# A DeepFM kernel whose sixteen blocks of 32 samples are all worked singly, with three gathers made of single-row DMAs

**Profiler page.** One profiled execution on the slowest core, in us unless ns is written; L12 is line 12 of the kernel. 1 busy time (PEld: TensorE's weight loads), 2 busy tenths in 40 slices (PEclk: granted clock), 3 DMA queues, 4 the chain that ended last, 5 costly groups with the idle time before them and its releaser, 6 DMA issues.

```text
span 141.7 us, 5559 instructions
## 1 busy us (share of the span) xinstructions
PE 108.3 (76%) x2260; PEld 100.2 (71%) x2260; DVE 37.8 (27%) x192; ACT 26.4 (19%) x114; POOL 96.9 (68%) x106
## 2 busy tenths in 40 slices
PE   0003796384399999982879998999999889998982
PEld 0003786284399998981879988989898787877871
DVE  0551000000041400000054203353426243625331
ACT  0000400000009132000044332131323131312221
POOL 0577777777777777787777777777787777777300
PEclk9999999969959999999699999999999999999999
DMA  3999993222111101111101111111111111121100
GB/s 75 281 353 395 360 347 52 17 12 14 15 19 14 18 13 19 15 15 15 14 12 19 17 15 19 17 20 19 19 19 19 17 16 19 19 24 14 14 5 0
DMA packets 7209, 8.45 MB, mean 60 GB/s; under 512 B 3024, under 2 KB 5297, under 8 KB 7183
## 3 DMA queue, kind: packets, MB, share of 16 engines
q10 hardware_dynamic: 2921, 6.23, 13.1%
q0 software_dynamic: 3264, 1.73, 10.8%
q1 hardware_dynamic: 998, 0.14, 1.3%
HBM read 8.09 MB, written 0.00 MB: 57 GB/s over the span
## 4 chain that ended last, share of the span: by engine, by line
POOL 66%; issue 22%; DMA 5%; PE 3%; DVE 1%; POOLq 1%; ACT 1%; DVEq 0%
POOL quad_rows L244 61%; POOL pair_rows L244 5%; DMA quad_rows<-table,row_id 3%; DMA slot<-slots 2%; PE ps L524 1%; POOLq L76 1%; PE ps L510 1%; PE ps L536 0%; DVE h_t L400 0%; DVE h_t L411 0%; ACT r L644 0%; ACT r L636 0%; ACT probs L649 0%; PE ps_row L558 0%; DVE r L416 0%
## 5 line engine op out<-in xcount | busy, mean ns | idle before, releaser
L244 POOL DMA_INDIRECT quad_rows<-table,row_id x94 | 89.0, 947 | 28.7 <-issue 28.7
L424 PE MATMUL ps<-x_t,w_sb 128*128 128x128 f32 (+1 forms) x224 | 37.2, 338 | 26.5 <-DVE x_t L295 13.5
L424 PEld LDWEIGHTS ps<-x_t,w_sb 128*128 128x128 f32 (+1 forms) x224 | 34.9, 247 | 28.6 <-issue 23.4
L510 PE MATMUL ps<-w_sb,x_t 128*32 128x128 f32 (+1 forms) x896 | 30.1, 274 | 1.8 <-DVE x_t L358 1.8
L510 PEld LDWEIGHTS ps<-w_sb,x_t 128*32 128x32 f32 (+1 forms) x896 | 23.8, 110 | 3.5 <-DVE x_t L358 3.1
L424 PE MATMUL ps<-h,w_sb 128*128 128x128 f32 x160 | 18.5, 275 | 0.0
L424 PEld LDWEIGHTS ps<-h,w_sb 128*128 128x128 f32 x160 | 18.2, 192 | 0.0
L524 PE MATMUL ps<-w_sb,h_t 128*32 128x128 f32 x512 | 15.6, 274 | 2.5 <-DVE h_t L400 2.5
L524 PEld LDWEIGHTS ps<-w_sb,h_t 128*32 128x32 f32 x512 | 13.5, 110 | 4.7 <-DVE h_t L400 4.7
L295 DVE STREAM_TRANSPOSE x_t<-quad_rows 128x128 f32<-128x128 f32 x12 | 3.7, 312 | 48.7 <-DMA quad_rows<-table,row_id 48.6
L244 POOL DMA_INDIRECT pair_rows<-table,row_id x8 | 7.7, 964 | 6.7 <-DVE row_id L283 4.5
(11 more groups left out here) (71 smaller groups left out, 67.9 us busy)
## 6 DMA issues: line engine op xcount, KB each, us to landing
w_sb<-w ACTq DMA_DIRECT2D x7, 512.0 KB, 9.1
quad_rows<-table SPq DMA_DIRECT2D x224, 0.1 KB
w_sb<-w ACTq DMA_DIRECT2D x2, 1024.0 KB, 13.0
quad_rows<-table,row_id POOLq DMA_INDIRECT x94, 2.8
quad_rows<-table ACTq DMA_DIRECT2D x32, 0.1 KB
w_sb<-w ACTq DMA_DIRECT2D x1, 312.0 KB
pair_rows<-table,row_id POOLq DMA_INDIRECT x8, 3.7
slot<-slots SPq DMA_DIRECT2D x1, 78.0 KB, 4.3
```

The lines of the kernel that those rows point to most:

```text
L244: pool.indirect_dma_start(out=dst, out_offset=None, in_=table, in_offset=bass.IndirectOffsetOnAxis(ap=row_id[:, at:at + 1], axis=0),).then ...
L424: return nc.tensor.matmul(ps_, w[0:rhs.shape[0], k, m * P:m * P + P], rhs, start=start, stop=stop, skip_group_check=True)
L510: mm = nc.tensor.matmul(in_quarter(tail_l0[half], j), x_t[0:rows_, k, tail_cols[n]], quarter(w0_sb[0:rows_, k, :], j)[:, some], start=(i = ...
```

**Old kernel.**

- time, median of 3 runs: 143.45 us (143.24 to 144.63)
- time of the profiled execution: 143.55 us
- span of the profiled execution: 141.7 us, mean granted clock 0.964
- PE busy: 108.3 us (76%)
- POOL busy: 96.9 us (68%)
- DVE busy: 37.8 us (27%)
- ACT busy: 26.4 us (19%)
- chain that ended last: POOL 66%, issue 22%, DMA 5%, PE 3%

**Computes.**

```python
emb = emb_tables[f_idx, x_sparse]            # 512 samples, 26 features, 32 numbers each
lin = lin_tables[f_idx, x_sparse]
linear_logit = lin.sum(axis=1)
s = emb.sum(axis=1)
fm_logit = 0.5 * ((s * s).sum(axis=-1) - (emb * emb).sum(axis=(1, 2)))
h = jnp.concatenate([emb.reshape(512, 26 * 32), x_dense], axis=1)   # 832 + 13 columns
h = relu(h @ W0 + b0)                        # 1024
h = relu(h @ W1 + b1)                        # 512
h = relu(h @ W2 + b2)                        # 256
return sigmoid(linear_logit + fm_logit + (h @ Wout + bout)[:, 0])
```

**Patch.** All sixteen blocks are worked in the way of the tails; the two groups and their buffers are gone. Three quads, the fifth of blocks 7, 11 and 15, come as single-row DMAs: 300 issued by SyncE and 84 by ScalarE, of these 24 ahead of its first relu and then six behind the sigmoid of each of the first ten blocks. GpSimd issues 101 gathers, and a pair's gather now stands one block ahead of its use. The first piece of the slots has 14 columns in place of 26, and the weights' DMAs are issued once it has landed. Layer 0's PSUM is doubled (one set for each of two blocks), and the first slice of the next block's layer 0 is laid ahead of layer 1. Gathers of a block wait until the block four before it has been transposed. In the diff tail_l0_slices becomes l0_slices, and so on; names aside, the layers' matmuls are those of the tails.

```diff
-GROUPS = [range(0, 4), range(4, 8)]
-TAILS = range(8, 16)
+BLOCKS = 16
+RING = 4
 QUARTERS = P // BLOCK
-BY_ROW = ((0, 14), (0, 15))
-ACT_ROWS = 32
+BY_ROW = ((4, 7), (4, 11), (4, 15))
+ACT_EARLY = 24
+ACT_PER_BLOCK = 6
+ACT_BLOCKS = 10
...
+def gather_order():
+
+    order = [(TAIL_SLICE, 0)]
+    for b in range(BLOCKS):
+        if b % 2 == 1 and b != BLOCKS - 1:
+            order.append((TAIL_SLICE, b // 2 + 1))
+        order += [(q, b) for q in range(QUADS) if (q, b) not in BY_ROW]
+    return order
...
         def fetch_rows(queue, engine, singles):
             queue.wait_ge(first_bytes_ready, 1)
-            for first in range(singles[0], singles[-1] + 1, LOADED):
+            for first in range(singles.start, singles.stop, LOADED):
                 _, at = nc.values_load_multi_w_load_instructions(
-                    first_byte[0:1, first:first + LOADED], engines=[engine], min_val=0,
+                    first_byte[0:1, first:min(first + LOADED, singles.stop)], engines=[engine], min_val=0,
                     max_val=(rows - 1) * ROW_BYTES,
                     skip_runtime_bounds_check_because="VectorE has clamped these rows into the table")
...
         def _(sp):
-            for n, some in enumerate((slice(0, FIRST), slice(FIRST, GATHERS))):
-                sp.dma_start(slot[:, :, some], slots[:, :, some]).then_inc(slot_loaded[n], 16)
+            sp.dma_start(slot[:, :, 0:FIRST], slots[:, :, 0:FIRST]).then_inc(slot_loaded[0], 16)
             sp.dma_start(single_slot[:], single_slots).then_inc(single_slot_loaded, 16)
-            fetch_rows(sp, mybir.EngineType.SP, range(ACT_ROWS, SINGLES))
+            sp.dma_start(slot[:, :, FIRST:GATHERS], slots[:, :, FIRST:GATHERS]).then_inc(slot_loaded[1], 16)
+            fetch_rows(sp, mybir.EngineType.SP, range(P))
+            fetch_rows(sp, mybir.EngineType.SP, range(P + ACT_EARLY + ACT_BLOCKS * ACT_PER_BLOCK, SINGLES))
...
-            for g, blocks in enumerate(GROUPS):
-                if g < 2:
-                    pool.wait_ge(ids_ready, g + 1)
-                for pair in range(blocks[0] // 2, blocks[-1] // 2 + 1):
-                    gather(gathered[g][TAIL_SLICE], pair_rows[:, pair, :], pair_column(g, pair))
-                for q in range(QUADS):
-                    for b in blocks:
-                        gather(gathered[g][q], quad_rows[:, q, b, :], quad_column(g, q, b))
-            for n, b in enumerate(TAILS):
-                if n % 2 == 0:
-                    gather(tail_pairs[n // 2], pair_rows[:, b // 2, :], tail_pair_column(b // 2))
-                for q in range(QUADS):
-                    if (q, b) in BY_ROW:
-                        continue
-                    gather(tail_gathered[n][q], quad_rows[:, q, b, :], tail_column(q, b))
+            pool.wait_ge(ids_ready, 1)
+            for at, (k, b) in enumerate(gather_order()):
+                if at == FIRST:
+                    pool.wait_ge(ids_ready, 2)
+                if k == TAIL_SLICE:
+                    gather(pair_gathered[b], pair_rows[:, b, :], at)
+                else:
+                    if k == 0 and b >= RING:
+                        pool.wait_ge(x_ready[b - RING], SLICES)
+                    gather(gathered[b % RING][k], quad_rows[:, k, b, :], at)
...
             row_ids(0, slice(0, FIRST))
-            row_ids(1, slice(FIRST, GATHERS))
...
+            row_ids(1, slice(FIRST, GATHERS))
...
+            def turn_quads(n, quads):
...
+                        before = sum((q, b) not in BY_ROW for b in range(n % RING, n, RING))
+                        dve.wait_ge(gathered[n % RING][q], before * 16 + 16)
...
+                    if n % 2 == 0 and n + 2 < BLOCKS:
+                        turn_pair(n + 2)
+                    turn_quads(n + 1, [0])
...
+            l0_slices(0, range(SLICES))
+            for n in range(BLOCKS):
+                more = n + 1 < BLOCKS
+                l1_bias(n)
+                if more:
+                    l0_slices(n + 1, [0])
+                l1_all(n)
+                if more:
+                    l0_slices(n + 1, [1, 2])
+                sum_features(n)
+                l2_all(n)
+                if more:
+                    l0_slices(n + 1, [3])
+                logits(n)
+                if more:
+                    l0_slices(n + 1, [4, 5, 6])
 
...
+            act.wait_ge(slot_loaded[0], 16)
             act.dma_start(x_t[PAIR:TAIL, TAIL_SLICE, :], dense_t).then_inc(dense_loaded, 16)
             act.dma_start(w0_sb[0:TAIL, TAIL_SLICE, :], w0[QUADS * P:IN, :]).then_inc(w0_loaded[TAIL_SLICE], 16)
             act.dma_start(col[:], columns).then_inc(col_loaded, 16)
...
             for k in range(QUADS):
                 act.dma_start(w0_sb[:, k, :], w0[k * P:k * P + P, :]).then_inc(w0_loaded[k], 16)
+            act.wait_ge(zeroed, 3)
+            act.dma_start(bias_row[0:1, :], bias).then_inc(bias_loaded, 16)
+            act.dma_start(out_weight[:], out_weights).then_inc(out_weight_loaded, 16)
...
-            act.dma_start(out_weight[:], tail_out).then_inc(tail_out_loaded, 16)
-            act.wait_ge(zeroed, 3)
-            act.dma_start(bias_row[0:1, :], tail_bias).then_inc(tail_bias_loaded, 16)
             act.wait_ge(warm_set, 1)
             nc.scalar.activation(warm[:], warm[:], ACT.Sigmoid)
-            fetch_rows(act, mybir.EngineType.Activation, range(ACT_ROWS))
+            fetch_rows(act, mybir.EngineType.Activation, range(P, P + ACT_EARLY))
             act.wait_ge(col_loaded, 16)
-            for g in range(len(GROUPS)):
-                activate_group(g)
-
-            for n, b in enumerate(TAILS):
+            for n in range(BLOCKS):
                 for part_ in range(2):
-                    act.wait_ge(tail_l0_done, 2 * n + part_ + 1)
+                    act.wait_ge(l0_done, 2 * n + part_ + 1)
...
+                if n < ACT_BLOCKS:
+                    mine = P + ACT_EARLY + n * ACT_PER_BLOCK
+                    fetch_rows(act, mybir.EngineType.Activation, range(mine, mine + ACT_PER_BLOCK))
```

More of the change, by code:

```diff
@@ L19, with deepfm @@
 ORDER = [TAIL_SLICE] + list(range(QUADS))
-GROUPS = [range(0, 4), range(4, 8)]
-TAILS = range(8, 16)
+BLOCKS = 16
+RING = 4
 QUARTERS = P // BLOCK
-BY_ROW = ((0, 14), (0, 15))
-ACT_ROWS = 32
+BY_ROW = ((4, 7), (4, 11), (4, 15))
+ACT_EARLY = 24
+ACT_PER_BLOCK = 6
+ACT_BLOCKS = 10
 LOADED = 16
[L28 to L50, removed]
+def gather_order():
[5 more added lines that the diff above has]
+    return order
+def deepfm(nc, table, slots, single_slots, w0, w1, w2, dense_t, columns, bias, out_weights, out):
     rows, ROW = table.shape
@@ L65, in deepfm @@
     ROW_BYTES = 4 * ROW
-    FIRST = pair_column(1, GROUPS[1][0] // 2)
+    FIRST = 2 * QUADS + 2
     M1, M2, M3 = H1 // P, H2 // P, H3 // P
[L68 to L73, removed]
+    assert BATCH == BLOCKS * BLOCK and D == BLOCK and QUADS * P + TAIL == IN and H3 == 2 * P
+    BOUT, SEL = 0, 1
     COLUMNS = columns.shape[1]
@@ L119, in deepfm @@
         out_weight = sb("out_weight", [P, H3 // QUARTERS])
[L120 to L125, removed]
+        r1 = sb("r1", [P, BLOCKS, H1 // QUARTERS])
+        r2 = sb("r2", [P, BLOCKS, H2 // QUARTERS])
+        h1_t = sb("h1_t", [P, BLOCKS, M1, BLOCK])
+        h2_t = sb("h2_t", [P, BLOCKS, M2, BLOCK])
+        r3 = sb("r3", [P, BLOCKS, H3 // QUARTERS])
+        dnn = sb("dnn", [P, BLOCKS])
         s_sq = sb("s_sq", [P, BATCH])
@@ L144, in deepfm @@
         warm_set = sem("warm_set")
-        weight_set = sem("weight_set")
         id_step = sem("id_step")
         ids_ready = sem("ids_ready")
-        gathered = [[sem(f"gathered{g}_{k}") for k in range(SLICES)] for g in range(len(GROUPS))]
-        x_ready = sem("x_ready")
+        stored = sem("stored")
+        weight_set = sem("weight_set")
+        zeroed = sem("zeroed")
+        one_set = sem("one_set")
+        bias_loaded = sem("bias_loaded")
+        out_weight_loaded = sem("out_weight_loaded")
+        pair_gathered = [sem(f"pair_gathered{n}") for n in range(BLOCKS // 2)]
+        gathered = [[sem(f"gathered{b}_{q}") for q in range(QUADS)] for b in range(RING)]
+        x_ready = [sem(f"x_ready{b}") for b in range(BLOCKS)]
         l0_done = sem("l0_done")
-        h1_ready = sem("h1_ready")
+        r1_ready = sem("r1_ready")
+        h1_t_ready = sem("h1_t_ready")
         l1_done = sem("l1_done")
-        h2_ready = sem("h2_ready")
+        r2_ready = sem("r2_ready")
+        h2_t_ready = sem("h2_t_ready")
         l2_done = sem("l2_done")
-        h3_ready = sem("h3_ready")
+        dnn_ready = sem("dnn_ready")
+        emb_step = sem("emb_step")
+        emb_ready = sem("emb_ready")
         squares_ready = sem("squares_ready")
-        emb_step = sem("emb_step")
-        emb_sum_ready = sem("emb_sum_ready")
         lin_ready = sem("lin_ready")
+        pair_part_ready = sem("pair_part_ready")
         part_ready = sem("part_ready")
-        pair_part_ready = sem("pair_part_ready")
         part_full = sem("part_full")
```

(240 more changed lines are left out.)

163 lines of the change are left out of this document (7 added, 156 removed).

**Effect.** The edit cost 16.0% of the run time.

| | before | after |
|---|---|---|
| time, median of six runs each | 143.54 us | 166.51 us |
| ratio, 95% interval | | 1.160 (1.156 to 1.164) |
| span of the profiled execution | 141.7 us | 163.9 us |
| mean granted clock of TensorE | 0.964 | 0.906 |

The change makes the kernel 16% slower. These are lines of the page of the kernel after: the slices of TensorE and GpSimd, the granted clock, and the chain that ended last.

A forecast was written before the change was run, and what follows sets the result against it. GpSimd's gathers (last sigmoid near 138.1 us, time about 141.5) and the block chain with ScalarE's fetches (last sigmoid at 138) were to end nearly together; with a little added, 141.9 us, between 140.3 and 145.2.

The forecast's parts named there:

- One gather fewer and an earlier start: GpSimd's gathers: one fewer saves 1.25 us, and the first comes 0.7 us earlier (an estimate).
- the case that GpSimd bounds: GpSimd's gathers still set the end: last sigmoid near 138.1 us in place of 140.0, time about 141.5 us.
- Single blocks, where the data is there: Chain behind the gathers: a block takes 6.43 us sigmoid to sigmoid, below the 8 us of its gathers' issue.
- Six fetches cost 2.3 us: ScalarE between sigmoid and next relu, ten blocks: six fetches cost 2.3 us, relu about 1.2 us later, block 7.6 us.
- First term: ScalarE's queue time for the fetches behind a sigmoid: 0.39 us each, 2.3 us for six, relu about 1.2 us later.
- Second term: TensorE's lower clock after its wait for the late relu; the prediction gave it no time.
- the fetches' traffic: Rival in the filled-wait experiments: traffic slows layer 1, which stays at 3.0 to 3.6 us at clock 1.00; no chance given.
- The strongest way to slower: ScalarE's fetches: register loads make them dearer, blocks take 8.0 us, work lags behind the gathers, time about 146 us; slower 0.18.
- SyncE's 300 fetches end near 125 us: SyncE's queue: 300 row fetches at 0.39 us each end near 125 us, in time for the last block.

**Why the prediction was wrong.**

Main cause: the six row fetches that ScalarE issues behind each of ten sigmoids lie on the path from block to block. They hold up the next block's first relu, and TensorE, idle meanwhile, then works at a lower clock in nine of the ten blocks. Each of these ten blocks takes 9.87 us on average in place of 6.2 to 6.4. With the fetches taken from between sigmoid and relu (the third quad gathered by GpSimd instead) the kernel took 141.78 us; with as many fetches moved behind the squares, four at a time in fifteen blocks, where ScalarE waits for layer 1 anyhow, 141.64 us; as the change has them, 166.51 us.

- *One gather fewer and an earlier start end GpSimd's work sooner.* Right where the blocks keep up. I had put 0.7 us for the earlier start; the first gather came at 3.89 us in place of 4.98, so 1.09. With the fetches behind the squares the last gather came at 129.33 us in place of 131.57 and the last sigmoid at 137.74 in place of 140.00; my figure for the case that GpSimd bounds was 138.1 us, a time of 141.5. In the changed kernel itself the last gather came only at 135.78 us, as GpSimd waited 7.8 us in all for earlier blocks to be transposed, which it did not with the fetches behind the squares.
- *Single blocks, where the data is there, take 6.2 to 6.4 us, less than GpSimd needs for a block's gathers.* Right: 6.2 to 6.4 us in the first blocks without the fetches in the way, and in the last five blocks of the changed kernel, which have none, 6.32 on average.
- *Six fetches cost 2.3 us, so the relu comes 1.2 us later and the block takes 7.6 us.* This is the step that failed. The place was right, the size was not. First term: I took 0.39 us a row from a run of 32 rows, and part of it as hidden where ScalarE waits anyhow. That wait was 0.95 us in the block that I took it from (1.23 us to the relu, less 0.28 for the sigmoid), so the sum was short even by its own figures: 1.4 us later, a block of 7.8. And a visit of six rows pays for a load of its addresses of its own, 0.67 or 1.24 us, and then issues for 2.1 us, so it holds the queue for 3.24 us on average and not 2.3: the relu came 3.52 us after the sigmoid in place of 1.23, so 2.3 us later. Second term, put at nothing: TensorE's clock. After that wait the mean granted clock from relu to sigmoid was 0.73 to 0.75 in nine of the ten blocks, so part of each stretch ran at 1.2 GHz and part at 2.4 (in one, 36.3 to 39.5 us read 0.50), and the same work took 6.35 us on average (4.77 in the one block that kept 1.00). Together 9.87 us and not 7.6; ten times 2.3 us is 23 us, and the last sigmoid came at 162.14 us and not near 138.
- *The clock is the cause of the second term, not the fetches' traffic.* With the fetches left in place and 24 matmuls whose results nobody reads laid into TensorE's wait, the clock stayed at 1.00 from relu to sigmoid in all ten blocks, relu to sigmoid fell to 5.05 us, sigmoid to relu stayed at 3.51, and the time fell from 166.51 to 154.66 us. So of the 25 us between 166.51 and 141.7, the clock has about 12 and the queue time of the fetches about 13, an estimate from these three times. The Trainium skill says in "TensorE: Matmul & The Clock Gate", Part 1, that a gate sets TensorE's clock by how busy it has been of late, at half or full rate; the trace agrees, with means of 0.73 to 0.75 after nine of the ten waits and 1.00 where the wait was filled.
- *The strongest way to slower was 8.0 us a block and 146 us.* The mechanism named (register loads that make the fetches dearer) was there, but by itself it already gives 8.56 us a block and about 155 us, as the kernel with the filled wait shows; the clock added the rest.
- *SyncE's 300 fetches end near 125 us.* Right: its queue began to wait for the fifteenth sigmoid, of 156.36 us, 31.9 us ahead of it, so at 124.5. GpSimd's last gather, too, was still 26 us ahead of the last sigmoid.

**What to carry to other kernels.**

A DMA issue is work of the engine whose queue issues it: price it with its register loads, per visit and not per row of a long run, and lay it where that engine waits anyhow. Here 60 issues cost 25 us behind the sigmoid, the clock's part included, and nothing that shows behind the squares, four at a time (141.64 us, and 141.78 without them). When a change lets TensorE wait in each turn of a loop, read the granted clock of the stretch behind the wait, as the work there can take longer than in the rows it was priced from, here a quarter from relu to sigmoid and half for layer 1 alone (3.1 us, the mean of nine blocks, in place of 1.96).

**What the runs showed of the hardware.**

- Loading six addresses into registers took ScalarE's queue 0.67 us and 1.24 us in turn, from block to block. Why it alternates stays open. With the stretch beside the sigmoid, which starts together with the load, these loads took 0.93 to 0.95 and 1.51 to 1.52 us. Ones of 16 addresses on the same queue took 1.22 to 1.31 us, so a load did not get shorter in proportion to its addresses.
- Behind waits of TensorE of 1.8 to 2.8 us, one in each of ten blocks, the mean granted clock from relu to sigmoid was 0.73 to 0.75 in nine of them and 1.00 in one. It was not the wait itself that read low: in one block it was 1.00 during the wait (33.9 to 35.8 us) and 0.50 from 36.3 us on, when layer 1 was running. With at most 1.0 us of the wait left, the rest filled by 24 matmuls of about 1.5 us, it stayed at 1.00 from relu to sigmoid in all ten.
- Matmuls without any use made the kernel 12 us faster, and 56 in place of 24 gained nothing (167.58 to 171.84 us in four runs), as they overran the wait.
